# Convolution stage of a hybrid block: moments of the residual rows on ScalarE, the output's rows one product later, softmax sums by column groups

## The edit

The moments of z for groups 2 to 7 go to ScalarE, one step ahead, as a sum and a sum of squares of centred rows. The sums of the exponentials become four matmuls with 512 columns, each into 32 partitions of one bank; ScalarE copies the bank, and four small matmuls fold the four parts. On VectorE the second tile's gate comes ahead of the output's rows, and these and the routing moments follow the fourth product (`product(3)`) and no longer the third.

```diff
+            def copy_sums(i, q):
+                eng.wait_ge(s["sums_ready"], grp(i, q))
+                eng.wait_ge(s["norm_ready"], grp(i, q) - 1)
+                eng.activation(sums_parts[:, :], bank[7][:, :], ACT.Copy).then_inc(s["sums_copied"], 1)
...
+            def z_step(ins):
+                ins.then_inc(s["z_sums"], 1)
+                z_steps[0] += 1
+                eng.wait_ge(s["z_sums"], z_steps[0])
+
+            def z_moments(g):
+                eng.wait_ge(x_back[g], 16)
+                eng.wait_ge(s["rstd_z"], grp(*row(g - 1)))
+                for j in range(GT):
+                    ins = eng.activation(not_read[:, j, :], tile_of(X, *row(g), j), ACT.Copy, accum_out=z_sum[:, j:j + 1])
+                z_step(ins)
+                z_step(eng.activation(neg_mean["z"][:, :], z_sum[:, :], ACT.Copy, scale=-1.0 / C))
+                for j in range(GT):
+                    ins = eng.activation(not_read[:, j, :], tile_of(X, *row(g), j), ACT.Square, bias=neg_mean["z"][:, j:j + 1],
+                                         accum_out=z_square[:, j:j + 1])
+                z_step(ins)
+                eng.activation(var_eps["z"][:, :], z_square[:, :], ACT.Identity, scale=1.0 / C,
+                               bias=z_eps[:, 0:1]).then_inc(s["var_z"], 1)
...
                 if next_:
                     tanh(*row(g + 1), 1)
+                if now:
+                    copy_sums(*row(g))
+                if next_:
                     tanh(*row(g + 1), 2)
...
                 if late:
                     gap_exp(*row(g - 1), 1)
+                if g + 3 in ALL:
+                    z_moments(g + 3)
...
+                if step == 3:
+                    chain(eng.tensor_reduce(fold[:, :], ident[:, :].rearrange("p (g n) -> p n g", n=32), AX.X, ALU.add))
...
-                if ahead:
+                if g + 2 in range(2):
                     eng.wait_ge(x_back[g + 2], 16)
                     moments(chain, "z", at_x(g + 2), 1.0, LN_EPS)
...
-                if late:
-                    v_rows(chain, *row(g - 1))
-                    route_moments(chain, *row(g - 1), 1)
-                if now and next_:
                     gate(*row(g + 1), 1)
                 if now:
                     invert(*row(g))
                 for j in range(1, GT):
                     if now:
                         product(*row(g), j + 2)
+                    if late and j == 1:
+                        v_rows(chain, *row(g - 1))
+                        route_moments(chain, *row(g - 1), 1)
...
-                for j in range(GT):
-                    for g in range(4):
-                        mm = eng.matmul(bank[7][:, H * j:H * (j + 1)], eT[q % 2][:, g, P * j:P * (j + 1)],
-                                        same_head[:, :], start=(g == 0), stop=(g == 3))
+                for g in range(4):
+                    mm = eng.matmul(bank[7][32 * g:32 * (g + 1), :], pick[:, 0, :], eT[q % 2][:, g, :],
+                                    start=True, stop=True)
+                mm.then_inc(s["sums_ready"], 1)
+
+            def fold_sums(i, q):
+
+                eng.wait_ge(s["sums_copied"], grp(i, q))
+                for j in range(GT):
+                    mm = eng.matmul(bank[7][:, H * j:H * (j + 1)], sums_parts[:, P * j:P * (j + 1)], fold[:, 0:H],
+                                    start=True, stop=True)
                 mm.then_inc(s["norm_ready"], 1)
...
                 if now:
                     weigh(*row(g))
                     add(*row(g), 2)
+                    fold_sums(*row(g))
```

More of the change, by code:

```diff
@@ L84, in hybrid_block @@
         same_head = sb("same_head", [P, H])
+        fold = sb("fold", [P, 32])
+        sums_parts = sb("sums_parts", [P, GN])
         pick = sb("pick", [P, 2, 32])
@@ L168, in hybrid_block @@
         attT = att_two("attT", [P, GN])
+        z_sum, z_square = sb("z_sum", [P, GT]), sb("z_square", [P, GT])
+        z_eps = sb("z_eps", [P, 1])
+        not_read = sb("not_read", [P, GT, C])
         choice = two("choice", [P, TOPK, GT, SLOT_W])
@@ L228, in hybrid_block @@
             "x_kept", "x_convolved", "x_stored",
-            "var_z", "rstd_z", "z_ready", "zT_ready", "ci_ready",
+            "var_z", "z_sums", "rstd_z", "z_ready", "zT_ready", "ci_ready",
             "gate_ready", "dyn_ready", "tanh_ready", "gated_ready", "energy_ready", "max_ready",
-            "sub_ready", "eT_ready", "exp_ready", "prod_ready", "prod_added", "norm_ready",
+            "sub_ready", "eT_ready", "exp_ready", "prod_ready", "prod_added", "sums_ready", "sums_copied", "norm_ready",
             "inv_ready", "inv_widened", "inv_spread", "inv_copied", "conv_ready", "v_out", "var_v", "rstd_v", "v_normed", "x_shifted")}
@@ L440, in _ @@
             eng.memset(one[:, :], 1.0 + 1e-12)
+            eng.memset(z_eps[:, :], LN_EPS)
             eng.memset(before[:, :], 1.0).then_inc(s["consts_pool"], 1)
@@ L634, in _ @@
                  "xbT_copied", "silu_ready", "tanh_ready", "exp_ready",
-                 "xbT_high", "xf_copied", "z_ready", "v_normed", "attT_copied", "inv_widened", "inv_copied")
+                 "xbT_high", "xf_copied", "z_ready", "v_normed", "attT_copied", "sums_copied", "inv_widened", "inv_copied")
             def copy_rows(i, q):
@@ L789, in z_rows @@
                 normed("z", z[(i * GPB + q) % 3], lambda j: tile_of(X, i, q, j), "z_ready")
+            z_steps = [0]
+            def z_step(ins):
[15 more added lines that the diff above has]
+                               bias=z_eps[:, 0:1]).then_inc(s["var_z"], 1)
             def v_rows(i, q):
@@ L812, in fill @@
                 exp(*row(0), GT - 1)
+                z_moments(2)
             fill()
@@ L1263, in _ @@
                  "xfT_ready", "logits_ready", "pos_ready", "xbT_ready", "g_ready", "u_ready", "y_ready",
-                 "zT_ready", "gate_ready", "dyn_ready", "energy_ready", "eT_ready", "prod_added", "norm_ready", "v_out",
+                 "zT_ready", "gate_ready", "dyn_ready", "energy_ready", "eT_ready", "prod_added", "sums_ready", "norm_ready", "v_out",
                  "attT_ready", "inv_spread")
```

## The computation

```python
x = x + attention(layernorm(x))
x = x + experts(layernorm(x))
z = layernorm(x)                                    # "z": the residual rows' moments
avg = cumsum(z, axis=1) / arange(1, l + 1)
ci = avg by heads                                   # 16 heads of 8 channels
dyn, gate = split(ci @ W_pe + b_pe)                 # 31 taps each
w = softmax(stt_energy + sigmoid(gate) * dyn)       # over the taps, per row and head
out = sum over taps kk of w[..., kk] * padded[:, kk:kk + l]
v = out @ W_fc.T + z
x = x + layernorm(v) * gamma + beta                 # "v": the output's rows
x = x + experts(layernorm(x))                       # "r": the routing moments
```

## Where the time went without the edit

| what | before |
|---|---|
| time, median of 3 runs | 966.76 us (965.35 to 968.2) |
| time of the profiled execution | 965.75 us |
| its span | 964.0 us |
| busy in the span: TensorE, VectorE, ScalarE, GpSimd | 786.7, 602.8, 314.5, 561.2 us |
| busy in 610 to 640 us: TensorE, VectorE, ScalarE, GpSimd | 27.02, 29.00, 10.03, 17.30 us |
| busy in 670 to 700 us: TensorE, VectorE, ScalarE, GpSimd | 19.11, 25.62, 6.29, 12.45 us |
| granted TensorE clock, 610 to 640 us | 0.94 |

### Its profile

One profiled execution on the slowest core, in us unless ns is written; L12 is line 12 of the kernel. 1 busy time (PEld: TensorE's weight loads), 2 busy tenths in 40 slices (PEclk: granted clock), 3 DMA queues, 4 the chain that ended last, 5 costly groups with the idle time before them and its releaser, 6 DMA issues. The chain is left out here.

```text
span 964.0 us, 15897 instructions
## 1 busy us (share of the span) xinstructions
PE 786.7 (82%) x5360; PEld 615.1 (64%) x5360; DVE 602.8 (63%) x1469; ACT 314.5 (33%) x720; POOL 561.2 (58%) x471
## 2 busy tenths in 40 slices
PE   4878772598999998478988989989651799999995
PEld 3666551598999998234434435444221799999995
DVE  5476666358545543268899999999871245554442
ACT  2323211243444443122235133243122344444441
POOL 5045777167777776210344754655466267787875
PEclk9978555799999999689999998899775799999998
DMA  9994211232444442552245235145001234444432
GB/s 201 228 194 107 64 58 59 65 77 29 80 84 84 87 80 25 129 117 39 71 117 122 64 80 121 34 105 127 22 23 44 61 72 83 84 84 83 80 28 24
DMA packets 103378, 80.41 MB, mean 83 GB/s; under 512 B 16400, under 2 KB 86800, under 8 KB 103312
## 3 DMA queue, kind: packets, MB, share of 16 engines
q1 hardware_dynamic: 76176, 62.61, 27.4%
q0 software_dynamic: 27136, 16.96, 12.9%
HBM read 45.63 MB, written 35.98 MB: 85 GB/s over the span
## 5 line engine op out<-in xcount | busy, mean ns | idle before, releaser
L1381 PE MATMUL bank<-xbT_hi,w_lo 128*128 128x256 f32 x640 | 196.0, 306 | 7.3 <-DVE xbT_lo L1029 7.2
L510 POOL DMA_INDIRECT slots<-choice,scatter_at x128 | 153.6, 1200 | 70.8 <-issue 43.1
L1382 PE MATMUL bank<-xbT_lo,w_hi 128*128 128x256 f32 x640 | 182.5, 285 | 0.0
L1383 PE MATMUL bank<-xbT_hi,w_hi 128*128 128x256 f32 x640 | 182.4, 285 | 0.0
L1038 DVE TENSOR_TENSOR hid<-silu_g,bank 128x512 f32<-128x512 f32 x160 | 109.8, 686 | 91.7 <-PE bank L1383 80.2
L696 ACT ACTIVATE silu_g<-bank 128x512 f32<-128x512 f32 x160 | 94.3, 590 | 198.5 <-PE bank L1383 198.4
L548 POOL DMA_INDIRECT resid<-yb,send_at x80 | 126.1, 1576 | 54.0 <-DVE yb L1048 29.9
L1406 PE MATMUL bank<-w_sb,hid 128*128 128x128 f32 x1280 | 155.6, 275 | 0.0
L548 POOL DMA_INDIRECT out<-yb,send_at x80 | 125.1, 1564 | 51.7 <-DVE yb L1048 26.5
L1406 PEld LDWEIGHTS bank<-w_sb,hid 128*128 128x128 f32 x1280 | 149.8, 192 | 0.0
L1168 DVE TENSOR_TENSOR arena_w<-taps,arena 128x2048 f32<-128x2048 f32 x64 | 145.5, 2280 | 3.6 <-ACT arena L767 2.6
(11 more groups left out here) (177 smaller groups left out, 1195.1 us busy)
## 6 DMA issues: line engine op xcount, KB each, us to landing
taps<-ci_pad SPq DMA_DIRECT2D x56, 257.5 KB, 5.7
slots<-arena_w SPq DMA_DIRECT2D x16, 650.0 KB, 12.3
xb<-slots SPq DMA_DIRECT2D x16, 650.0 KB, 6.5
w_sb<-w12T SPq DMA_DIRECT2D x16, 512.0 KB, 3.7
w_sb<-w3T SPq DMA_DIRECT2D x16, 256.0 KB, 4.2
taps<-ci_pad SPq DMA_DIRECT2D x8, 257.0 KB, 8.2
resid<-X SPq DMA_DIRECT2D x8, 256.0 KB, 2.4
slots<-choice,scatter_at POOLq DMA_INDIRECT x128, 2.4
```

The costliest lines, as they stand in the source:

```text
L510: eng.indirect_dma_start(slots[r], bass.IndirectOffsetOnAxis(scatter_at[p][:, n:n + 1], 0), (xf, xf_twin)[n % TOPK][p][:, n // TOPK, :], None,
L1381: eng.matmul(to, ws[1], xs[0], start=True, stop=False)
L1382: eng.matmul(to, ws[0], xs[1], start=False, stop=False)
L1383: return eng.matmul(to, ws[0], xs[0], start=False, stop=True)
```

## On the chip

New time over old: 1.0086, so slower.

With the change the kernel takes 976.23 us (median of 4 runs, 974.4 to 976.98) against 966.49 us before in the same comparison (4 runs, 965.35 to 968.2): a ratio of 1.0086, 95% interval 1.0058 to 1.0114. It is slower by 9.7 us, where 6 us less were forecast.

A forecast was written before the change was run, and what follows sets the result against it. VectorE was taken to bound the loop. Some 1.0 us a group gave 6 us in six groups, plus 1 us in the two others, minus 1 us in the last product loop: 6 us less, 961 us, range 954 to 967.

The forecast's parts named there:

- That VectorE sets the pace, and that 1.46 us a group can be taken off it: Convolution loop: VectorE busy 29.0 of 30 us; moving six groups' moments off it saves at most 8.8 us.
- forecast 4 to 5: ScalarE in the loop: the moved moments cost it 4 to 5 us, fitting in its 7.65 us idle gap.
- That only part of it arrives: Loop groups: VectorE still waits 0.89 us for TensorE's first static product, so 1.46 - 0.89 us a group is kept.
- That the narrow sums' 3.64 us on TensorE become about 1.06 + 1.06 us: Softmax sums on TensorE: four wide matmuls and four folding ones replace 32 narrow ones, 1.5 us less.
- The step that failed: the new waits on VectorE: VectorE's new order: waits of 0.66 and 0.45 us should go, though the gate may wait for its tanh.
- a net 0.4 us a group: VectorE's order in each group: the gain counted in the sum 1.46 - 0.89 + 0.4, some 1.0 us.
- The last product loop: mis-sized: Last product loop: later routing moments leave the router less time, giving back 1 us.
- The strongest way to the other side: Loop groups: moments overrun ScalarE's gap or routing chain comes late, 1.5 us a group lost, 972 us; slower 0.11.

## Afterwards

### Why the prediction was wrong

The main cause of the 9.7 us that the kernel became slower: the change puts the inversion of the softmax's sums ahead of VectorE's fourth product and takes away the 2.9 us of work, the output's rows and the routing moments, that had stood ahead of it; at the same time the sums now come over a copy on ScalarE that is queued behind the output's normed rows. So VectorE, which sets the pace, stops 0.8 to 0.9 us in each of groups 0 to 6 and 5.96 us in the last product loop (group 7, which has no next group's softmax between its products), 12.3 us in all, where before it waited for the sums once, 1.5 us. With the inversion alone moved behind the fourth product and the routing moments, and the rest of the change kept, the kernel took 962.32 us, a ratio of 0.9927 (0.9901 to 0.9954) against 1.0086 with the change.

**That VectorE sets the pace, and that 1.46 us a group can be taken off it: right.** With the change the moments took ScalarE 3.5 us (532.7 to 536.2 us in one group, forecast 4 to 5), and behind them it stood idle for another 3.9 to 4.3 us in all six groups. So they held up nothing in its queue.

**That only part of it arrives: right, but it was still overrated.** The forecast kept 1.46 - 0.89 us a group of it. With the moments moved alone the five steady groups gained 1.4 us together, 0.3 us each, and the kernel took 967.86 us, a ratio of 0.999 (0.9965 to 1.0016).

**That the narrow sums' 3.64 us on TensorE become about 1.06 + 1.06 us: right in size, and it misled.** The prediction priced the sums as TensorE's time and never as a chain. The four wide matmuls end after 1.06 us, but the copy on ScalarE begins 1.4 us later, behind other work in its queue, and takes 0.62 us; the folding follows, and the whole takes 4.2 us in a steady group. The Trainium skill, TensorEngine Tiling (Array Packing), section Performance Considerations, warns that tiling speeds up the matmuls but not the emptying of PSUM, which can become the bottleneck. The trace agrees in that TensorE stands idle 1.25 us ahead of the folding, for the copy.

**The step that failed: the new waits on VectorE.** The prediction saw that the second tile's gate may wait for its tanh behind the normed output, and counted a net 0.4 us a group as won by the order. It asked of the order which waits go and, of the new ones, named the gate's alone. The inversion's it put at nothing: it did not ask what the inversion's operand now hangs on, nor that the work taken from ahead of it had covered that. In a steady group the waits of 0.45 us (for the output's normed rows) and 0.66 us (for the second static product) went, as forecast, and 1.14 us (gate) and 0.91 us (inversion) came. The five steady groups, from the second to the seventh division of the output by the sums, took 191.36 us in place of 186.98 us, where about 5 us less were counted. With the whole order put back and the rest kept, they took 184.01 us and the kernel 962.5 us.

By the Trainium skill, Trainium Architecture — The Big Picture, section Inside one NeuronCore, each engine runs its own stream of instructions and meets the others only at semaphores. The trace shows what this means for an early wait: with the inversion moved, the last loop's fourth product follows the third with no idle time (4.49 us for the two), while with the change it starts 8.7 us after it (702.74 - 694.03), though it needs nothing of the inversion.

**The last product loop: mis-sized.** The later routing moments were counted as 1 us lost in it; the loop lost 6.0 us (35.70 against 29.68 us from one division to the next). Of these 2.2 us are the inversion's wait, 5.96 us against 3.77 us for the normed output before. The other 3.8 us are the wait for the choice of experts, 4.42 against 0.60 us. From the routing rows' variance to the logits of the choice it is 11.2 us, against 10.0 us before, and VectorE has less to do meanwhile: three products, where before there were an inversion and four products, 2.6 us more.

The length of that chain isn't settled by the later routing moments alone. With the inversion moved behind them and the rest of the change kept, three products stand there as well, but the chain took 8.0 us and the choice waited 0.86 us. The 3.1 us between the two chains lie on GpSimd, 1.8 us, and for the rest on TensorE. On GpSimd the power that makes the inverse root took 2.98 us where a product of VectorE followed the moments at once, in the kernel with the change, in the one with the narrow sums put back and in the one with the copy of the sums ahead of the normed rows, and 1.01 us in the other five kernels, where the inversion stands between. That a product running beside it is what makes the power longer was not tried by itself. On TensorE the last addition and the router matmuls meet a lower clock with the change: from 702 to 726 us the granted clock is 0.50, the lower level of 1.2 GHz, after stretches in which TensorE had stood idle (3.15 us ahead of the folding, 2.79 us ahead of the next addition), and the eight router matmuls take 1.88 us against 1.06 us before and with the inversion moved.

With the old order in the last loop alone the kernel took 968.72 us, a ratio of 0.9997 (0.9981 to 1.0013): its last stretch fell from 35.70 to 29.08 us, and the kernel broke even. The copy of the sums put ahead of the normed rows in that loop alone gave 971.26 us and shortened the inversion's wait to 2.15 us. So it is the place in two queues, the inversion's on VectorE and the copy's on ScalarE, and not the sums' work, that costs the time.

**The strongest way to the other side** was named as the moments overrunning ScalarE's gap or a late routing chain in every group, at 1.5 us a group and 972 us. The direction was that, and the time came near, but by luck: in the steady groups it was the gate and the inversion that waited, and the choice came late in the last loop only.

What stays open: with the moments on ScalarE and order and sums as before, the first two groups took 4.5 us longer in the one profiled execution than before (82.3 us against 77.8 us from the first product to the second division), though the medians of the two kernels differ by 1 us the other way. The granted TensorE clock was lower there (0.77 against 0.97 from 435 to 450 us), but what brings it down was not tried.

### What to carry to other kernels

When work is moved back in a pacing engine's queue, look at what now stands at its place: for each instruction that moves forward, follow its operand back through the other engines' queues and ask what had covered its wait. A step that saves an engine's time by adding a hop over another engine is a longer chain; it pays only where its consumer can stand late, and here moving the consumer, an instruction of half a microsecond, decided the sign. The last turn of a software pipeline needs a look of its own, since the work that hides waits in the others is missing there.

### What the runs showed of the hardware

ScalarE's sum along a row shows up as two instructions: the activation itself (0.30 us for a plain copy of 128 columns, 0.39 us with Square and a bias) and a separate read of the accumulator of 0.19 us each. This is the group of them in the kernel after, by line, 415 to 730 us; the columns are busy us and mean ns, then idle before:

```profile
L818 ACT ACTIVATE not_read<-X,neg_mean_z 128x128 f32<-128x128 f32 x24 | 9.3, 390 | 0.2
...
L814 ACT ACTIVATE not_read<-X 128x128 f32<-128x128 f32 x24 | 7.1, 300 | 0.0
...
L814 ACT ACTIVATION_READ_ACCUMULATOR not_read<-X 128x1 f32 x24 | 4.6, 193 | 0.0
L818 ACT ACTIVATION_READ_ACCUMULATOR not_read<-X,neg_mean_z 128x1 f32 x24 | 4.5, 187 | 0.0
```

So the reads are over a third of the busy time of the moments' activations (9.1 of 25.5 us). They overlap with their neighbours, though: in the timeline the plain copies with their reads follow each other every 0.29 us and the squares every 0.39 us, and all of it takes the 3.5 us named above.

GpSimd's small multiplication behind the routing rows' inverse root (128x4) takes 2.09 us in the steady groups of the kernel before, where a product of VectorE starts 0.2 us ahead of it, and 0.20 us in those of the kernel after, where the softmax's steps of 0.69 us run on VectorE. No run here tries the cause by itself.
